# Late wide groups in two halves around the propagation, in the bank of gate G

## What was changed

The late wide groups are issued in two halves of one column block each. In a step that has a group, the GRU's x products of all three gates come first, then half a group, then the propagation product (every fourth step), then the other half, then the reset and update products with the state. The group goes to the bank of gate G, whose LSTM product of the next step now waits until ScalarE has taken the group; the wait of the first half is for gate G's sum. The propagation's bias is written once, with the three others in step 17, and no longer anew. The candidate product stands behind all four LSTM products in rough LSTM steps, and behind the first two in the later ones, in every step. ScalarE takes the group ahead of the reset gate's tanh, and puts back the kept x product of gate G only behind that.

```diff
@@ -291,10 +291,6 @@
 
             return gru_at(i - 1)
 
-        def candidate_first(i):
-
-            return i - 1 > GRU_LATE and len(groups_at(i - 1)) > 0
-
         def propagated_at(i):
 
             return [g for g in candidate_at(i) if gru_prop(g)]
@@ -341,15 +337,11 @@
 
         def wide_bank(q):
 
-            return WIDE_BANKS[q % len(WIDE_BANKS)] if q < FRONT else gru_bank(P_)
+            return WIDE_BANKS[q % len(WIDE_BANKS)] if q < FRONT else G_
 
         def kept_at(i):
 
             return kept[:, i % KEPT_RING]
-
-        def p_biased(g):
-
-            return g // CHUNK + 1 if g + GRU_LATE <= LATE_STEPS[-1] + CHUNK else p_biased(g - CHUNK)
 
         def state_before(g):
             return h_prop[:] if g % CHUNK == 0 else h[:, (g - 1) % RING]
@@ -552,7 +544,7 @@
                                      stop=last and m == n == N - 1 and w == parts - 1)
                 return ins
 
-            def lstm_wide(q):
+            def lstm_wide(q, halves=(0, 1)):
 
                 s, k, half = GROUPS[q]
                 pe.wait_ge(loaded_x[next(c for c, (row, count) in enumerate(X_PARTS) if row <= first_row(s) < row + count)], 16)
@@ -561,24 +553,20 @@
                 if q < FRONT:
                     if q >= len(WIDE_BANKS):
                         pe.wait_ge(wide_taken, q - len(WIDE_BANKS) + 1)
-                elif q == FRONT:
-                    pe.wait_ge(max_read, SCALES)
-                else:
-                    pe.wait_ge(wide_taken, q)
-                for at, m in enumerate(range(N)[HALVES[half]]):
+                for at in halves:
+                    m = half * (N // 2) + at
                     for n in range(N):
                         ins = mm(ps[:, wide_bank(q), at * WIDE_COLS:(at + 1) * WIDE_COLS],
                                  arena[:, lstm_x(LSTM_ORDER[k]), n * D + m * P:n * D + (m + 1) * P],
                                  xs[:, first_row(s):first_row(s) + WIDE, n, :], start=at == n == 0, stop=at == 1 and n == N - 1)
-                ins.then_inc(wide_mm, 1)
-
-            def lstm_late(i):
-
-                propagated = max(0, (i - GRU_LATE) // CHUNK)
+                if halves[-1] == 1:
+                    ins.then_inc(wide_mm, 1)
+
+            def lstm_late(i, half):
+
                 for q in groups_at(i):
-                    if propagated:
-                        pe.wait_ge(p_sum, propagated)
-                    lstm_wide(q)
+                    pe.wait_ge(gate_sum, 4 * i + 2)
+                    lstm_wide(q, (half,))
 
             def lstm_h_products(i, gates=range(4)):
                 pe.wait_ge(h_ready, i + 1)
@@ -588,6 +576,8 @@
                     g = LSTM_ORDER[k]
                     if i == 1:
                         pe.wait_ge(wh_high, k + 1)
+                    if g == G_ and i > GRU_LATE and groups_at(i - 1):
+                        pe.wait_ge(wide_taken, groups_until(i - 1))
                     if not lstm_rough(i):
                         pe.wait_ge(x_kept, 4 * (i - LSTM_ROUGH) + k + 1)
                     fast_product(g, lstm_h(g), h_parts, True, True, lstm_rough(i)).then_inc(gate_mm, 1)
@@ -619,7 +609,6 @@
                 pe.wait_ge(g_ready, g + 1)
                 if g >= CHUNK:
                     pe.wait_ge(p_sum, g // CHUNK)
-                pe.wait_ge(p_bias, p_biased(g))
                 fast_product(gru_bank(P_), gru_h(P_), g_parts, True, True, gru_rough(g)).then_inc(p_mm, 1)
 
             pe.wait_ge(identity_made, 2)
@@ -638,28 +627,32 @@
                 for q in groups_at(i):
                     lstm_wide(q)
             for i in range(GRU_LATE, STEPS + 1):
-                first, second = (candidate_at(i), []) if candidate_first(i) else ([], candidate_at(i))
-                for g in first:
+                leading = (0, 1, 2, 3) if lstm_rough(i) else (0, 1)
+                for _ in lstm_at(i):
+                    lstm_h_products(i, leading)
+                for g in candidate_at(i):
                     gru_c(g)
                 for _ in lstm_at(i):
-                    lstm_h_products(i, (0, 1))
-                for g in second:
-                    gru_c(g)
-                for _ in lstm_at(i):
-                    lstm_h_products(i, (2, 3))
+                    lstm_h_products(i, range(len(leading), 4))
                 if i == GRU_LATE:
-                    lstm_late(i)
                     pe.wait_ge(wg_low, GRU_PIECES)
                     pe.wait_ge(gru_bias, 1)
                 for g in gru_at(i):
                     gru_x_products(g, (R_,))
-                for g in propagated_at(i):
-                    gru_p(g)
+                if groups_at(i):
+                    for g in gru_at(i):
+                        gru_x_products(g, (Z_, C_))
+                    lstm_late(i, 0)
+                    for g in propagated_at(i):
+                        gru_p(g)
+                    lstm_late(i, 1)
+                else:
+                    for g in propagated_at(i):
+                        gru_p(g)
+                    for g in gru_at(i):
+                        gru_x_products(g, (Z_, C_))
                 for g in gru_at(i):
-                    gru_x_products(g, (Z_, C_))
                     gru_rz(g)
-                if i > GRU_LATE:
-                    lstm_late(i)
             pe.wait_ge(ones_made, 1)
             pe.wait_ge(near_made, 1)
             mm(ps[0:1, Z_, 0:1], near_part[:], ones[:], start=True, stop=True).then_inc(near_mm, 1)
@@ -804,10 +797,11 @@
                 real = 1.0 if g == G_ else 0.5
                 tanh(gates[:, g], pre[:, g], real if lstm_rough(i) else lstm_back(k)).then_inc(gate_tanh, 1)
 
-            def put_back(i):
+            def put_back(i, gates=range(4)):
 
                 act.wait_ge(x_back[i % KEPT_RING], 16 * BACK_PARTS * (i // KEPT_RING + 1))
-                for k, g in enumerate(LSTM_ORDER):
+                for k in gates:
+                    g = LSTM_ORDER[k]
                     act.wait_ge(gate_sum, 4 * (i - 1) + k + 1)
                     nc.scalar.activation(slots(g)[:, 3], kept_at(i)[:, k], ACT.Identity,
                                          scale=h_sum_scale[:, k:k + 1]).then_inc(x_kept, 1)
@@ -842,13 +836,10 @@
                 for s in blocks_at(i):
                     scale_block(s)
             for i in range(GRU_LATE, STEPS + 1):
-                first, second = (candidate_at(i), []) if candidate_first(i) else ([], candidate_at(i))
-                for g in first:
-                    gru_gate(C_, g, c_sum, cand_tanh, g + 1, back[:, 4:5])
                 for _ in lstm_at(i):
                     lstm_gate(i, 0)
                     lstm_gate(i, 1)
-                for g in second:
+                for g in candidate_at(i):
                     gru_gate(C_, g, c_sum, cand_tanh, g + 1, back[:, 4:5])
                 for _ in lstm_at(i):
                     lstm_gate(i, 2)
@@ -856,14 +847,22 @@
                     lstm_cell(i)
                 for g in propagated_at(i):
                     gru_p(g)
-                if LSTM_ROUGH <= i + 1 < LSTM_STEPS:
-                    put_back(i + 1)
+                kept_next = [i + 1] if LSTM_ROUGH <= i + 1 < LSTM_STEPS else []
+                for n in kept_next:
+                    put_back(n, range(1 if groups_at(i) else 4))
+                for q in groups_at(i):
+                    wide_take(q)
+                    for n in kept_next:
+                        act.wait_ge(wide_taken, q + 1)
+                        put_back(n, (1,))
                 for g in gru_at(i):
                     gru_gate(R_, g, r_sum, r_tanh, g + 1, back_half[:, 4:5])
+                if groups_at(i):
+                    for n in kept_next:
+                        put_back(n, (2, 3))
+                for g in gru_at(i):
                     gru_gate(Z_, g, z_sum, z_tanh, g + 1, back_half[:, 4:5])
                     gru_za(g)
-                for q in groups_at(i):
-                    wide_take(q)
                 for s in blocks_at(i):
                     scale_block(s)
 
@@ -1171,13 +1170,9 @@
 
             def gru_biases():
                 dve.wait_ge(wide_taken, FRONT)
-                for gate in (R_, Z_, C_):
+                for gate in (R_, Z_, C_, P_):
                     last = fast_bias(slots(gru_bank(gate))[:, 0], (4 + gate) * N)
                 last.then_inc(gru_bias, 1)
-
-            def propagation_bias(i):
-                dve.wait_ge(wide_taken, groups_until(i - 1))
-                fast_bias(slots(gru_bank(P_))[:, 0], (4 + P_) * N).then_inc(p_bias, 1)
 
             def total(dst, tiles, done, by=1):
                 v.tensor_reduce(out=dst, in_=tiles.rearrange("p m k s -> p m s k"), axis=AX.X, op=ALU.add).then_inc(done, by)
@@ -1368,17 +1363,10 @@
                 lstm_state(i)
                 weights_at(i)
             for i in range(GRU_LATE, STEPS + 1):
-                first, second = (candidate_at(i), []) if candidate_first(i) else ([], candidate_at(i))
-                for g in first:
```

(9 more changed lines are left out.)

## The computation

```python
def lstm_step(h, c, x_t):                      # Wx, Wh: 512 x 2048
    a = x_t @ Wx + h @ Wh + b
    i, f, o = sigmoid(a[:, :H]), sigmoid(a[:, H:2*H]), sigmoid(a[:, 2*H:3*H])
    g = tanh(a[:, 3*H:])
    c = f * c + i * g
    return o * tanh(c), c

def gru_step(h, x_t, prop):                    # prop: every 4th row, not the last
    z = sigmoid(concat(x_t, h) @ Wz + bz)
    r = sigmoid(concat(x_t, h) @ Wr + br)
    h_cand = tanh(concat(x_t, r * h) @ Wh + bh)
    h_new = (1 - z) * h + z * h_cand
    return (tanh(h_new @ Wp + bp) if prop else h_new), h_new

x1 = x + lstm(x, cond_1024)
out = x1 + gru(x1, cond_1024)
```

## Where the time went without the edit

| | |
|---|---|
| time, median of 3 runs | 1095.91 us (1090.81 to 1097.41) |
| the profiled execution's own time | 1098.12 us |
| its span on the slowest core (core 2) | 1096.4 us |
| spans of the eight cores | 1081.1 to 1096.4 us |
| mean granted TensorE clock of the cores | 0.987 to 0.992 |
| busy: TensorE / VectorE / ScalarE / GpSimd | 1057.7 / 784.6 / 491.8 / 214.0 us |
| chain that ended last, share of TensorE | 92% |

### Profiler output for the unedited kernel

The page is one execution under the profiler, slowest core; times in us unless marked ns, Lnnn a source line. Parts: engine busy times, 40 slices in busy tenths (PEclk is TensorE's granted clock), DMA queues, the critical chain, the costliest instruction groups (busy, mean ns, idle before and its releaser), DMA issues.

```text
span 1096.4 us, 64193 instructions; the slowest of 8 cores (1081.1 to 1096.4 us)
## 1 busy us (share of the span) xinstructions
PE 1057.7 (96%) x28999; PEld 1015.4 (93%) x28999; DVE 784.6 (72%) x2236; ACT 491.8 (45%) x1362; POOL 214.0 (20%) x473
## 2 busy tenths in 40 slices
PE   8989999999999999999999999999999999999994
PEld 7878888888899999999999999999999999999994
DVE  1449555455666778878887777777888877887784
ACT  1253465444555444444444444444444444444441
POOL 0000000011111111123222222223222322222221
PEclk8999999999999999999999999999999999999997
DMA  9789333322212111111111111111111111111100
GB/s 287 201 252 266 112 95 88 87 76 56 61 49 67 30 32 34 33 31 39 41 43 31 36 42 33 38 38 34 43 41 33 38 40 39 35 41 37 31 15 15
DMA packets 59002, 72.40 MB, mean 66 GB/s; under 512 B 8032, under 2 KB 40800, under 8 KB 56416
## 3 DMA queue, kind: packets, MB, share of 16 engines
q1 hardware_dynamic: 56848, 55.10, 18.1%
q10 hardware_dynamic: 1872, 13.11, 4.1%
HBM read 47.20 MB, written 20.97 MB: 62 GB/s over the span
## 4 chain that ended last, share of the span: by engine, by line
PE 92%; DVE 3%; DMA 2%; issue 1%; ACT 1%; DVEq 0%; ACTq 0%
PE ps L550 72%; PE ps L570 19%; DMA arena<-in_weights 1%; DMA kept_store<-shared 1%; DVE g_both L1186 0%; ACT g_both L786 0%; DVE pre L1204 0%; ACT gates L786 0%; DVE pre L1186 0%; ACT shared L772 0%; DVE shared L1298 0%; DVE piece_max L1074 0%; DVE fresh L1291 0%; ACT arena L749 0%; DVE cell L1224 0%
## 5 line engine op out<-in xcount | busy, mean ns | idle before, releaser
L550 PE MATMUL ps<-h_parts,arena 128*128 128x64 f16 (+1 forms) x11712 | 367.8, 191 | 5.1 <-issue 2.4
L550 PEld LDWEIGHTS ps<-h_parts,arena 128*128 128x128 f16 x11712 | 350.4, 98 | 10.0 <-issue 5.5
L550 PE MATMUL ps<-x_parts,arena 128*128 128x64 f16 (+1 forms) x7776 | 245.1, 192 | 2.3 <-issue 1.8
L570 PE MATMUL ps<-xs,arena 128*128 128x256 f32 x1024 | 237.4, 391 | 3.4 <-DMA arena<-in_weights 3.4
L550 PEld LDWEIGHTS ps<-x_parts,arena 128*128 128x128 f16 x7776 | 233.2, 98 | 4.5 <-issue 3.6
L570 PEld LDWEIGHTS ps<-xs,arena 128*128 128x128 f32 x1024 | 197.3, 195 | 31.1 <-DMA xs<-in_x 3.6
L1186 DVE TENSOR_REDUCE g_both<-ps 128x128 f32<-128x384 f32 (+1 forms) x286 | 152.2, 532 | 68.6 <-PE ps L550 65.5
L1186 DVE TENSOR_REDUCE pre<-ps 128x128 f32<-128x384 f32 x320 | 174.6, 553 | 26.5 <-PE ps L550 26.1
L786 ACT ACTIVATE g_both<-g_both,back_half 128x128 f32<-128x128 f32 x176 | 70.7, 402 | 218.4 <-DVE g_both L1186 217.5
L786 ACT ACTIVATE gates<-pre,back_half 128x128 f32<-128x128 f32 x240 | 95.3, 397 | 145.4 <-DVE pre L1186 145.4
L550 PE MATMUL ps<-g_parts,arena 128*128 128x64 f16 (+1 forms) x4560 | 148.6, 192 | 8.7 <-DVE shared L1298 4.2
(11 more groups left out here) (113 smaller groups left out, 867.8 us busy)
## 6 DMA issues: line engine op xcount, KB each, us to landing
shared<-kept_store SPq DMA_DIRECT2D x416, 64.0 KB, 2.1
kept_store<-shared SPq DMA_DIRECT2D x32, 512.0 KB, 4.5
arena<-in_weights ACTq DMA_DIRECT2D x10, 1024.0 KB, 8.1
arena<-in_weights SPq DMA_DIRECT2D x5, 1024.0 KB, 12.8
out<-shared SPq DMA_DIRECT2D x16, 256.0 KB, 2.2
xs<-in_x ACTq DMA_DIRECT2D x2, 1024.0 KB, 9.2
xs<-in_x SPq DMA_DIRECT2D x1, 1024.0 KB, 20.6
xs<-in_x SPq DMA_DIRECT2D x1, 512.0 KB, 8.4
```

What stands on the lines that cost most here:

```text
L550: ins = mm(slots(b)[:, 1:1 + parts, m, :], part(piece, w)[:, n * D + m * P:n * D + (m + 1) * P], state[:, n, 0:parts, :], start=first and ...
L570: ins = mm(ps[:, wide_bank(q), at * WIDE_COLS:(at + 1) * WIDE_COLS], arena[:, lstm_x(LSTM_ORDER[k]), n * D + m * P:n * D + (m + 1) * P], x ...
```

## Measured

Run time went down by 0.74%.

| | before | after |
|---|---|---|
| time, median of 6 runs each | 1093.87 us (1090.81 to 1097.41) | 1085.99 us (1084.21 to 1089.01) |
| ratio, 95% interval | | 0.9926 (0.9902 to 0.9949) |
| span of the slowest core, profiled execution | 1096.4 us (core 2) | 1087.2 us (core 3) |
| spans of the eight cores | 1081.1 to 1096.4 us | 1074.0 to 1087.2 us |
| steps 17 to 33, median of the eight cores | 154.1 us (153.4 to 154.6) | 145.1 us (144.5 to 146.8) |

The change takes 0.74% away, about 8 us. Spans of whole cores scatter by ten microseconds and more, so the last row is the better measure here: on each core, the time from the first TensorE product with the propagated state (prop_parts) in step 17 to the first one in step 33. It holds the same products in both kernels, thirteen late groups among them. It gets 9.0 us shorter.

A forecast was written before the change was run, and what follows sets the result against it. The prediction took TensorE to bound the kernel, busy 1057.7 of 1096.4 us. Its terms: 1095.9 - 6.3 (idle) - 3.4 (clock) + 1.5 (step 17) = 1087.7 us; forecast 1088 us, range 1081 to 1096.

The forecast's parts named there:

- The waits of 4.2 us for the state and 2.1 us for the propagated state: Steps 17 to 30: TensorE's idle waits for GRU state and propagated state, to be covered by the half groups, saving 6.3 us.
- The chain of the propagation: Propagation chain ahead of the propagated state's use: put at about 1.3 us, covered by a half group of about 1.8 us.
- The way from the candidate product to the state: GRU candidate product to state: put at about 1.7 us, covered by a half group of about 1.8 us.
- The two groups of 5.39 us become 3.70 us: Clock term: two moved wide groups, slow shortly after rests of about a microsecond or more, would gain up to 3.4 us.
- the sum: Whole kernel: 1095.9 us less 6.3 of idle time and 3.4 of slow clock, plus 1.5 of new waiting, 1087.7 us.
- 1.5 us of waiting for the bias copies: Step 17: VectorE's bias copies end near 221.0, TensorE's LSTM products at 219.5; about 1.5 us of new waiting.
- Gate G's product just fits: Gate G's product waits for ScalarE's take, 0.84 plus some 0.2 us; reset, update and first gate's product give 1.2 us.
- The strongest way to a slower time: ScalarE queues take, put back and late reset tanh in fourteen steps: 1 us a step against 0.7 won, about 1101 us.

## Afterwards

### Why the prediction was right

It forecast 1088 us, about 8.2 us saved from the 1095.9 us known then; 8 us were measured (1093.87 to 1085.99 us, ratio 0.9926 with an interval of 0.9902 to 0.9949). The main cause is the place of the groups: TensorE has no slack here, and ready work of 3.5 us now stands in front of the products that wait for the GRU state and the propagated state. That took away 6.3 us of waits and the slow clock in two groups. Steps 17 to 33 (called the stretch here: from the first product with the propagated state in step 17 to the one in step 33) went from 154.1 to 145.1 us. With only the place undone, everything else of the change kept, the kernel took 1.014 times the time of before (interval 1.0111 to 1.0169), and the waits for the two states came back with 8.6 us; another 7.1 us there are waits of gate G's product, which the new bank brings when the group stands last, so that run shows that the place is needed and not what it is worth.

Point by point:

- The waits of 4.2 us for the state and 2.1 us for the propagated state go. Right: after the change none of the eight cores shows one. Both halves behind the propagation left one wait of 0.75 us; both ahead of it left three of 1.34 us and made steps 17 to 33 last 149.5 and not 145.1 us. The chain of the propagation had been put at about 1.3 us, which is right. The way from the candidate product to the state had been put at 1.7 us and takes about 1.95; the x products and the half group, 3.0 us together, cover it all the same.
- The two groups of 5.39 us become 3.70 us, because the rest before them goes. Right, and shown apart from the rest of the change: in the kernel before, with the rests of those two steps filled by products as narrow as those around them that nobody reads, all sixteen slow groups of the eight cores were gone and the stretch was 2.9 us shorter, though the waits for the two states lasted as long, to within 0.2 us.
- The move of the candidate product stood in no term of the sum, and it is no free part: alone it makes the stretch 2.9 us longer (157.0 us), while the change without it leaves TensorE 14.8 us waiting for the gated state, and the stretch at 162.8 us.
- In step 17, 1.5 us of waiting for the bias copies are new. Right: 1.55 us in the timeline, 1.7 us with the overlap that a rest costs.
- Gate G's product just fits behind ScalarE's take (its moving the group out of PSUM). Right: no wait for it with the halves ahead of the reset and update products; with the group behind them it waits 7.1 us in fourteen steps.
- The strongest way to a slower time, a queue on ScalarE of 1 us a step, did not come: TensorE does not wait once for the gated state (reset gate times state, the input of the candidate product), since all LSTM products of a rough step, or two of them later, stand in front of the candidate product. With that product in its old place it waits 13 times on core 3, up to 1.3 us.

Two terms were missing, and they nearly cancel. Each rest (idle time ahead of a product) costs about 0.16 us more than the profile's idle time, which gives 1.8 us more for eleven rests gone. And TensorE stands still with no semaphore to wait for, in the middle of x products, for 2.7 us on core 3 after the change, where core 2 before lost 0.6 us. The sum for these two cores: 6.3 us of waits, 1.8 us of overlap and 3.4 us of clock, less 2.1 us of new standstill, is 9.4 us; 154.4 - 145.3 = 9.1 us is what the stretch lost. With the 1.7 us of step 17 taken off, 7.4 us remain for the kernel, within the interval of the ratio (5.6 to 10.7 us). So the total met the forecast in part because two errors had opposite signs.

The standstills show on all eight cores after the change (1.8 to 3.0 us between 222 and 375 us, where before it was 0 to 0.7 us), and with the groups put back behind the update product too (1.8 to 2.3 us), though TensorE rests there for 16 us more; with the candidate in its old place it is 0 to 0.7 us. So it is not simply that TensorE rests less. The traces show what they wait for. After the change 26 of the 28 standstills on the eight cores stand at the same four products, the 3504th, 4008th, 4513th and 5018th of each core's stream of matmuls. With the groups put back, 24 of 25 stand at the last three of them, though 15 us and more later in time. And each ends 1.2 to 1.7 us after a transfer of 16 KB on the core's instruction queue (q8 in the page) has landed: the one of 1.45 us on core 3 ends at 308.65 us, and the transfer lands at 307.13 us. This holds for all 566 standstills between 224 and 1040 us in the traces of the kernels before and after and of the six others. In the kernel before, the last such transfer had landed 1.5 to 2.3 us ahead of the first three of these products on every core, and TensorE did not stop at them. By these times TensorE waits for its instructions. What stays open is why the transfers come late to these places after the change and not before; no run varied them.

### What to carry to other kernels

Where one engine is the bottleneck and still rests a little in front of products that wait for a recurrence, look for ready work that stands behind the wait and move it in front; its whole length need not be won, only the wait, and one block cut in two can cover two waits in a row. Check what the moved work used to cover: here it had hidden the candidate's input chain, and moving it without moving the candidate product made the stretch 8.7 us longer (162.8 us), where both together made it 9.0 us shorter. Price a rest of TensorE by the distance between starts, not by the idle time alone, and look at the next long products for a lower granted clock. Where TensorE stands still and no semaphore is named, compare the end of the standstill with the transfers of the instruction queue, and the place in the stream with that in other variants.

### What was not expected of the hardware

- A rest in front of narrow products was paid again afterwards by the clock: behind rests of 1.05 us, and of 0.98 and 0.58 us, the granted clock fell to 0.50 (1.2 GHz) and the following group took 5.39 and not 3.70 us. But not every rest does it: those of 0.85 us in step 23, and of 0.42 and 0.79 us in step 25, were followed by groups of 3.70 us on core 2, and the new one of 1.55 us by a slow group on only two of eight cores (5.39 and 4.75 us). What tells them apart was not found. The Trainium skill, "TensorE: Matmul & The Clock Gate", Part 1, ties the clock to how busy the engine has been recently, and names these two levels; the run with the filled rests agrees (granted clock 1.00 on core 3, no slow group behind the filled rests).
- The idle time that the trace gives for TensorE is short by about 0.16 us a rest, since a product's recorded end overlaps the next product's start by that much.
- TensorE can stand still for want of instructions in the middle of a product: 0.2 to 1.45 us at a time, 1.8 to 3.0 us a core in this part of the changed kernel, each ending 1.3 to 1.6 us after a 16 KB transfer of the instruction queue landed (1.2 to 1.7 us for all 566 in the traces of eight kernels). That it is this transfer which it waits for is read from these times; no run varied it.
